# A hybrid attention block: linear attention's quotients moved into the neighbour attention's program, the gate through a hyperbolic tangent, the mixing in two operations

## The chip, the cores and the metric

The program runs on one core of one Trainium2 chip. The metric is the device time of one execution in microseconds (us). The engines are named as the profile names them: PE (TensorE, matrix products), PEld (its weight loads, which can lie beside PE), DVE (VectorE), ACT (ScalarE), POOL (GpSimd) and SP (SyncE, which issues transfers here). "L507" is line 507 of the kernel before.

## What is computed

The reference is a chain of four blocks on one sequence of 2048 rows of 128 numbers, all in float32: a hybrid attention (changed here), a feed-forward block with its own local attention, a second attention, and the feed-forward block again. The first block, with `h` the normalised input:

```python
q, k = elu(h @ wq_lin + bq_lin) + 1, elu(h @ wk_lin + bk_lin) + 1
kv  = einsum('bsd,bse->bde', k, h @ wv_lin + bv_lin)
lin = einsum('bsd,bde->bse', q, kv) / (einsum('bsd,bd->bs', q, k.sum(axis=1))[..., None] + 1e-06)
win = window_attention(h @ wq_loc + bq_loc, ...)      # 16 heads of 8, 32 neighbours on either side
gate = sigmoid(maximum(concatenate([lin, win, h]) @ wg1 + bg1, 0) @ wg2 + bg2)
out = gate * lin + (1 - gate) * win
x = x + norm(x) + (out @ wo + bo)                      # the block's result is added to its own input
```

## The kernel before

The program is a row of stages. Each is a block of its own in which every engine gets its instructions in written order and waits on semaphores by hand; a stage begins when all engines have left the one before. The first block's stages are two normalisations (`anz`, `anh`), `a_project_phase` (names with `ap_`), a small addition (`add_phase`), `a_band_phase` (`aw_`, called the band stage here) and `a_gate_phase` (`ag_`, the gate stage). The rest of the program (`f0n`, `f0l`, `bn`, `by`, `bh`, `f1n`, `f1l`) is not touched.

The project stage leaves the summed key-value matrix `KV` (128x128) and the summed keys `KS` (the sums repeated over 128 columns), with the queries' features transposed in `qlinT` (128x2048).

The band stage goes over 16 tiles of 128 rows. For each tile PE makes scores (`score`, L486, into `psS`), DVE adds the bias and finds the negated maxima (`add` L540, `negate` L553; the first and the last tile also mask their outer edge, L545), ACT takes exponentials (L591), PE transposes them (`turn`, L495), DVE and ACT copy the transposed ones out (`keep`, L559 and L597), and PE weighs the values with them (`weigh`, L507: 64 small products, 128 recorded ones with their two passes, into `psO`). The last column of every head is its sum of weights. DVE inverts these (L564) and scales (`norm`, L567), PE transposes the result (`turn_out`, L515) and ACT copies it to `winT` (`finish`, L602). The order over tiles is written out by hand: in step i of DVE, `add` and `negate` of tile i, `keep` of tile i-1, `norm` of tile i-2; in step i of PE, `turn_out` of tile i-3, the second half of `turn` of tile i-1, `score` of tile i+1, the first half of `turn` of tile i, `weigh` of tile i-1. `psO` is one bank, so `weigh` waits for the `norm` of the tile before it.

The gate stage goes over four chunks of 512 rows: two products for numerator and denominator (L653, L654), the quotient in three DVE operations (`quotient`, L699 to L703) and a difference (L705), three products into `psG` (L659 to L662), a Relu on ACT, one product into `psH`, an exponential on ACT, five DVE operations for sigmoid and mixing (`mixed`, L710 to L718), four products with `wo` (L673), and two additions into `g.x` (`add`, L723 and L726). Every product in float32 is recorded as two passes, each with its weight load, and transposes as one.

Of the kernel before, what the change touches and what calls it, by code (L numbers as in the profile page):

```python
# [16 lines left out]
ALU = mybir.AluOpType  # L17
# [244 lines left out]
def a_project_phase(nc, g, hT, weights, ahead):  # L262
# [3 lines left out]
    with ExitStack() as ctx:  # L266
# [65 lines left out]
        def _(dve):  # L332
# [43 lines left out]
            dve.tensor_copy(g.KV[:], psA[:, 0:D]).then_inc(biased, 1)  # L376

            dve.tensor_copy(g.KS[:], psA[:, D:D + 1].broadcast_to([P, P])).then_inc(biased, 1)
# [36 lines left out]

class BiasSems:


    def __init__(self, sem):
# [13 lines left out]
        self.finished = sem("finished")  # L433

# [3 lines left out]
def a_band_phase(nc, g, k):  # L438
# [5 lines left out]
    with ExitStack() as ctx:  # L444
# [6 lines left out]
        rs = m.sb("rs", [P, 2, H])  # L451
        on = m.sb("on", [P, 2, D])
# [5 lines left out]
        out3 = psO[:, 0:H * (A_HD + 1)].rearrange("p (h d) -> p h d", h=H)  # L458
# [5 lines left out]
        def _(sp):  # L464
# [10 lines left out]
            for c in range(4):  # L475
                sp.wait_ge(k.v_moved[c], 80)

        @block.tensor
        def _(pe):
# [18 lines left out]
            def weigh(t):  # L498
# [3 lines left out]
                wait(pe, k.normed, t)  # L502
# [6 lines left out]
                last.then_inc(k.weighed, 1)  # L509

            def turn_out(t):

                pe.wait_ge(k.normed, t + 1)
                wait(pe, k.finished, t)
                pe.transpose(psW[:, 0:P], on[:, t % 2, :], g.ident[:]).then_inc(k.turned, 1)  # L515
# [17 lines left out]
        def _(dve):  # L533
# [28 lines left out]
            def norm(t):  # L562
# [4 lines left out]
                dve.tensor_tensor(on[:, t % 2].rearrange("p (h d) -> p h d", h=H), out3[:, :, 0:A_HD],  # L567
                                  bc(rs[:, t % 2], 2, A_HD), ALU.mult).then_inc(k.normed, 1)
# [16 lines left out]
        def _(act):  # L585
# [14 lines left out]
            def finish(t):  # L600
                act.wait_ge(k.turned, t + 1)
                act.copy(g.winT[:, t * P:(t + 1) * P], psW[:, 0:P]).then_inc(k.finished, 1)  # L602
# [14 lines left out]
def a_gate_phase(nc, g, hT, weights):  # L617


    with ExitStack() as ctx:  # L620
        m = Space(nc, ctx, "ag")
        wg1, wg2, wo, cols, bo = weights
        nbg2 = m.sb("nbg2", [P, 1])
        den = m.sb("den", [P, BANK])
        rden = m.sb("rden", [P, BANK])
        lin = m.sb("lin", [P, 2, BANK])
        g1 = m.sb("g1", [P, BANK])
        eg = m.sb("eg", [P, 2, BANK])
        e1 = m.sb("e1", [P, BANK])
        gate = m.sb("gate", [P, BANK])  # L630
        diff = m.sb("diff", [P, 2, BANK])
        gd = m.sb("gd", [P, BANK])
        mix = m.sb("mix", [P, 2, BANK])
        res = m.sb("res", [P, 4, D])
        psN = m.ps("psN", [P, 2, BANK])
        psD = m.ps("psD", [P, 2, BANK])
        psG = m.ps("psG", [P, BANK])
        psH = m.ps("psH", [P, BANK])
        psY = m.ps("psY", [P, BANK])
        bias_negated = m.sem("bias_negated")  # L640
        sums_done, quotient_step, lin_done = m.sem("sums_done"), m.sem("quotient_step"), m.sem("lin_done")
        diff_done, gate_in_done, relu_done = m.sem("diff_done"), m.sem("gate_in_done"), m.sem("relu_done")
        gate_out_done, exp_done, mix_step = m.sem("gate_out_done"), m.sem("exp_done"), m.sem("mix_step")
        mix_done, y_done, bo_added, x_updated = m.sem("mix_done"), m.sem("y_done"), m.sem("bo_added"), m.sem("x_updated")
        block = ctx.enter_context(nc.Block())
        NC = S // BANK

        @block.tensor
        def _(pe):
            def sums(c, s):  # L650
                cut = slice(c * BANK, (c + 1) * BANK)
                wait(pe, lin_done, c - 1)
                pe.matmul(psN[:, s, :], g.KV[:], g.qlinT[:, cut], start=True, stop=True)  # L653
                pe.matmul(psD[:, s, :], g.KS[:], g.qlinT[:, cut], start=True, stop=True).then_inc(sums_done, 1)  # L654

            def gate_in(c, s):
                cut = slice(c * BANK, (c + 1) * BANK)
                wait(pe, relu_done, c)
                pe.matmul(psG[:], wg1[:, 1, :], g.winT[:, cut], start=True, stop=False)  # L659
                pe.matmul(psG[:], wg1[:, 2, :], hT[:, c * BANK:(c + 1) * BANK], start=False, stop=False)  # L660
                pe.wait_ge(lin_done, c + 1)
                pe.matmul(psG[:], wg1[:, 0, :], lin[:, s, :], start=False, stop=True).then_inc(gate_in_done, 1)  # L662

            def gate_out(c, s):
                pe.wait_ge(relu_done, c + 1)
                wait(pe, exp_done, c)
                pe.matmul(psH[:], wg2[:], g1[:], start=True, stop=True).then_inc(gate_out_done, 1)

            def project(c, s):
                pe.wait_ge(mix_done, c + 1)  # L670
                wait(pe, bo_added, c)
                for j in range(4):
                    last = pe.matmul(psY[:, j * D:(j + 1) * D], mix[:, s, j * P:(j + 1) * P], wo[:], start=True, stop=True)  # L673
                last.then_inc(y_done, 1)

            pipeline(pe, NC, [(sums, 0), (gate_in, 1), (project, 2), (gate_out, 1)])

        @block.scalar
        def _(act):
            act.wait_ge(bias_negated, 1)  # L680

            def gates(c, s):
                act.wait_ge(gate_in_done, c + 1)
# [1333 lines left out]
```

## Time and profile before

| | us |
|---|---|
| three runs | 2492.36, 2492.56, 2495.14; median 2492.56 |
| the profiled execution: its time | 2495.97 |
| its span, from the first to the last instruction | 2494.2 |
| around the span | 1.8 |
| mean granted TensorE clock, as a share of full speed | 0.949 |
| busy: PE, DVE, ACT, POOL | 2207.2, 1898.8, 1727.3, 1597.8 |

Starts are counted from the beginning of the span. The band stage lies at 87.6 to 202.0, the gate stage at 202.0 to 258.6. A row of a timeline gives the start, the duration, engine, line, operation, output and inputs, how many instructions are merged (x), and in brackets the idle time of the engine ahead of it with what ended it.

### The profile page before, as it was taken

Reading aid. Unit: us, or ns where it says so; the run is one execution under the profiler, and the core shown is the slowest. Engines: PE = TensorE matmul, PEld = TensorE weight load, DVE = VectorE, ACT = ScalarE, POOL = GpSimd, SP = SyncE. Lnnn points to the kernel's source line nnn. Section 1 sums busy time; section 2 is a strip of 40 time slices with the busy share of each in tenths; the row PEclk is TensorE's granted clock in tenths of the full one; section 3 lists DMA queues with packets and bytes.
Section 4 is the critical chain, followed back from the end, with each engine's and each line's share of the span. In section 5 each row is a group of like instructions: output and inputs, shape, how many; then the busy total and the mean of one; then the engine's idle time right before and its main releaser. Section 6 shows DMA issues by size and latency. Waiting matters only on the chain. (4 is left out here: it accounts for less than half of the span.)

```text
span 2494.2 us, 45962 instructions
## 1 busy us (share of the span) xinstructions
PE 2207.2 (88%) x16472; PEld 1167.6 (47%) x16472; DVE 1898.8 (76%) x2676; ACT 1727.3 (69%) x3665; POOL 1597.8 (64%) x990
## 2 busy tenths in 40 slices
PE   3687579988967999999999999999999958898797
PEld 1463248746843333333333333333333314686487
DVE  6777877796766777787877877778788649778776
ACT  2682588698734777777777777777777748877885
POOL 3000572293213998999989999899999978425722
PEclk9888789999977999999999999999999979999999
DMA  2100102002000000000000000000000000110020
GB/s 72 44 4 1 29 22 64 15 2 53 19 24 1 1 1 1 1 1 1 1 1 1 1 1 1 1 1 1 1 1 1 1 19 11 44 42 15 21 50 18
DMA packets 35526, 36.38 MB, mean 15 GB/s; under 512 B 12948, under 2 KB 24360, under 8 KB 35304
## 3 DMA queue, kind: packets, MB, share of 16 engines
q1 hardware_dynamic: 35304, 33.45, 5.5%
q8 instruction: 135, 2.21, 0.4%
q14 instruction: 87, 0.71, 0.1%
HBM read 12.99 MB, written 1.05 MB: 6 GB/s over the span
## 5 line engine op out<-in xcount | busy, mean ns | idle before, releaser
L1659 POOL TENSOR_TENSOR bh_acc<-bh_acc,bh_pt 128x1024 f32<-128x1024 f32 x448 | 1059.2, 2364 | 106.7 <-ACT bh_pt L1894 50.5
L1796 DVE TENSOR_REDUCE bh_mx<-bh_psM 128x2 f32<-128x1024 f32 x512 | 622.2, 1215 | 249.6 <-PE bh_psM L1692 249.6
L1894 ACT ACTIVATE bh_pt<-bh_psS 128x1024 f32<-128x1024 f32 x512 | 496.9, 1022 | 275.7 <-PE bh_psS L1707 274.8
L1719 PE MATMUL bh_psO<-bh_pt,bh_v 128*64 128x512 f32 x2048 | 495.7, 605 | 0.0
L1707 PE MATMUL bh_psS<-bh_qT,bh_kT 64*128 64x512 f32 x2048 | 484.2, 591 | 1.4 <-ACT bh_psS L1882 1.4
L1882 ACT COPY bh_psS<-bh_row 128x1024 f32<-128x1024 f32 x321 | 324.9, 1030 | 0.0
L1692 PE MATMUL bh_psM<-bh_kr,bh_qr 64*128 64x512 f32 x1024 | 268.1, 518 | 20.9 <-DVE bh_mx L1796 16.5
L1707 PEld LDWEIGHTS bh_psS<-bh_qT,bh_kT 64*128 64x128 f32 x2048 | 193.8, 186 | 142.3 <-issue 94.7
L1829 DVE COPY bh_psS<-bh_row 128x1024 f32<-128x1024 f32 x191 | 232.7, 1219 | 30.1 <-ACT bh_pt L1894 30.0
L1692 PEld LDWEIGHTS bh_psM<-bh_kr,bh_qr 64*128 64x128 f32 x1024 | 105.0, 186 | 307.0 <-issue 302.4
L1719 PEld LDWEIGHTS bh_psO<-bh_pt,bh_v 128*64 128x64 f32 x2048 | 124.3, 136 | 221.4 <-issue 203.0
L1808 DVE RECIPROCAL bh_psW<-bh_psW 128x128 f32<-128x128 f32 x128 | 121.5, 953 | 25.9 <-PE bh_psW L1730 25.9
L1276 ACT ACTIVATE f0l_part<-f0l_ps,f0l_nb,f_rn 128x128 f32<-128x128 f32 x256 | 113.4, 465 | 20.7 <-DVE f0l_nb L1388 20.7
L1276 ACT ACTIVATE f1l_part<-f1l_ps,f1l_nb,f_rn 128x128 f32<-128x128 f32 x256 | 113.4, 464 | 18.7 <-DVE f1l_nb L1388 18.7
L1655 POOL TENSOR_TENSOR bh_acc<-bh_pt 128x1024 f32<-128x1024 f32 x32 | 75.7, 2364 | 67.6 <-ACT bh_pt L1894 67.6
L206 POOL TENSOR_SCALAR f0n_var<-f0n_var 128x4 f32<-128x4 f32 x4 | 1.5, 380 | 178.9 <-DVE f0n_var L191 178.9
L1007 POOL TENSOR_TENSOR f0l_part<-f0l_part,f0l_rs 128x512 f32<-128x512 f32 x32 | 33.3, 1041 | 122.6 <-DVE f0l_rs L1397 122.6
L1007 POOL TENSOR_TENSOR f1l_part<-f1l_part,f1l_rs 128x512 f32<-128x512 f32 x32 | 33.3, 1041 | 120.6 <-DVE f1l_rs L1397 120.6
L994 POOL TENSOR_TENSOR f_rn<-f1l_ssc,g_mhalf 128x16 f32<-128x16 f32 x32 | 93.6, 2926 | 2.7
L994 POOL TENSOR_TENSOR f_rn<-f0l_ssc,g_mhalf 128x16 f32<-128x16 f32 x32 | 93.6, 2926 | 2.7
L1058 PE MATMUL f0l_ps<-f_wqkv,f0l_qhT 128*128 128x512 f32 x128 | 64.1, 624 | 17.7 <-DVE f0l_part L1374 15.7
L591 ACT ACTIVATE aw_probs<-aw_biased,aw_nb 128x96 f32<-128x96 f32 x256 | 73.1, 369 | 9.0 <-DVE aw_nb L553 9.0
(309 smaller groups left out, 4073.4 us busy)
## 6 DMA issues: line engine op xcount, KB each, us to landing
f0l_rot<-f_V SPq DMA_DIRECT2D x64, 128.0 KB, 2.4
f1l_rot<-f_V SPq DMA_DIRECT2D x64, 128.0 KB, 2.4
f_wqkv<-in_wqkv SPq DMA_DIRECT2D x4, 768.0 KB, 4.3
g_tab<-in_tables SPq DMA_DIRECT2D x1, 2048.0 KB, 9.3
f_w<-in_w SPq DMA_DIRECT2D x4, 341.0 KB
a_v<-a_v SPq DMA_DIRECT2D x8, 144.0 KB, 2.7
f_fwo<-in_fwo SPq DMA_DIRECT2D x4, 256.0 KB
out_x<-g_x SPq DMA_DIRECT2D x1, 1024.0 KB, 5.1
```

What stands on the lines that cost most here:

```text
L994: pool.tensor_tensor(g.rn[:, t, :], ssc[:], bc(g.mhalf[:, 0], 1, 2 * H), ALU.pow).then_inc(kq.rn_done, 1)
L1276: last = act.activation(probs[:, u % 2, h, :], psS[u % 2][:, h % 2, h // 2 * P:(h // 2 + 1) * P], ACT.Exp, bias=nb[:, u % 2, h:h + 1], sca ...
L1655: pool.tensor_tensor(acc[:, j % 2], pt[:, (n - 1) % RING], pt[:, n % RING], ALU.add)\
L1659: pool.tensor_tensor(acc[:, j % 2], acc[:, j % 2], pt[:, n % RING], ALU.add).then_inc(k.summed, 1)
L1692: last = pe.matmul(psM[:, h, :], qr[half[h], j % 3, q * P:(q + 1) * P], kr[half[h], group(j) % 2, c * BANK:(c + 1) * BANK], start=True, st ...
L1707: last = pe.matmul(psS[:, 2 * (n % 2) + h, :], kT[half[h], group(j) % 2, kt * P:(kt + 1) * P], qT[half[h], j % 3, :], start=False, stop=Tr ...
L1719: last = pe.matmul(psO[half[h], :], v[:, kt, gr * B_HD:(gr + 1) * B_HD], pt[:, n % RING, h, :], start=kt == 0, stop=kt == KEYS - 1)
L1796: dve.tensor_reduce(mx[:, j % 2, q, :, c], psM[:], axis=AX.X, op=ALU.max).then_inc(k.topped, 1)
L1808: dve.reciprocal(psW[:, cut], psW[:, cut]).then_inc(k.inverted, 1)
L1829: dve.tensor_copy(psS[:, 2 * (n % 2):2 * (n % 2) + 2, :], row[:, j % 2]).then_inc(k.filled_dve, 1)
L1882: act.copy(psS[:, 2 * (n % 2):2 * (n % 2) + 2, :], row[:, j % 2]).then_inc(k.filled_act, 1)
L1894: act.activation(pt[:, n % RING], psS[:, 2 * (n % 2):2 * (n % 2) + 2, :], ACT.Exp).then_inc(k.exped, 1)
```

## The change

Three things are done at once.

*Quotients per tile.* `KV` becomes 144 columns wide: columns 0 to 7 zero, column 8 the summed keys, 9 to 15 zero, 16 to 143 the key-value matrix. In the band stage `weigh` gets one more product, the tile's `qlinT` columns with this `KV`, whose denominator falls into the sum column of a seventeenth "head" of `psO`; a product of a row of ones with 1e-6 is added onto it. DVE inverts 17 columns rather than 16 and makes a second scaled tile, PE transposes both in `turn_out`, and ACT copies both out, into `wlT`.

*Gate.* sigmoid(z) is written as (1 + tanh(z/2)) / 2: ACT takes Tanh with scale 0.5 and half the bias. Mixing is (tanh + 1) * diff and then 0.5 * that + win, two DVE operations. POOL makes the differences `diff` at the start of the gate stage.

*Order.* POOL adds `bo` into `g.x` during the band stage, in four pieces, so that one addition a chunk is left at the end. In the gate stage `psG`, `psH`, `psY`, `g1`, `gd` get two buffers each, and the loop order on PE is `gate_in` of chunk i, `gate_out` of i-1, `project` of i-2.

```diff
 # project stage
+            pool.memset(g.KV[:], 0.0).then_inc(ones_set, 1)
+            pool.memset(g.eps[:], 1e-6).then_inc(ones_set, 1)
-            dve.tensor_copy(g.KS[:], psA[:, D:D + 1].broadcast_to([P, P])).then_inc(biased, 1)
+            dve.tensor_copy(g.KV[:, L_AT:L_AT + D], psA[:, 0:D]).then_inc(biased, 1)
+            dve.tensor_copy(g.KV[:, A_HD:A_HD + 1], psA[:, D:D + 1]).then_inc(biased, 1)
 # band stage
+            pool.memset(one[:], 1.0).then_inc(k.made, 1)
+            for c in range(4):
+                pool.tensor_tensor(g.x[:, four, :], g.x[:, four, :], bc(bo[:], 1, 4), ALU.add).then_inc(k.made, 1)
...
-                wait(pe, k.normed, t)
+                wait(pe, k.normed, 2 * t)
...
+                pe.matmul(psO[:, at_lin:at_lin + L_AT + D], g.qlinT[:, t * P:(t + 1) * P], g.KV[:], start=True, stop=True)
+                pe.matmul(out3[:, H, A_HD:A_HD + 1], one[:], g.eps[:], start=False, stop=True,
+                          skip_group_check=True).then_inc(k.weighed, 1)
...
-                pe.transpose(psW[:, 0:P], on[:, t % 2, :], g.ident[:]).then_inc(k.turned, 1)
+                for i in range(2):
+                    last = pe.transpose(psW[:, i * P:(i + 1) * P], on[:, t % 2, i, :], g.ident[:])
...
+                dve.tensor_scalar(on[:, t % 2, 1], psO[:, at_lin + L_AT:at_lin + L_AT + D], rs[:, t % 2, H:H + 1], None,
+                                  ALU.mult).then_inc(k.normed, 1)
 # gate stage
+                pool.tensor_tensor(diff[:, c, :], g.wlT[:, 1, chunk(c)], g.wlT[:, 0, chunk(c)], ALU.subtract)\
...
-                act.activation(eg[:, s, :], psH[:], ACT.Exp, bias=nbg2[:], scale=-1.0).then_inc(exp_done, 1)
+                act.activation(tg[:, c % 2, :], psH[:, c % 2, :], ACT.Tanh, bias=hbg2[:], scale=0.5).then_inc(tanh_done, 1)
...
-                dve.tensor_scalar(den[:], psD[:, s, :], 1e-6, None, ALU.add).then_inc(quotient_step, 1)
-                dve.reciprocal(rden[:], den[:]).then_inc(quotient_step, 1)
...
-                dve.reciprocal(gate[:], e1[:]).then_inc(mix_step, 1)
...
+                dve.scalar_tensor_tensor(gd[:, c % 2, :], tg[:, c % 2, :], 1.0, diff[:, c, :], ALU.add, ALU.mult)\
...
+                dve.scalar_tensor_tensor(mix[:, c % 2, :], gd[:, c % 2, :], 0.5, g.wlT[:, 0, chunk(c)], ALU.mult, ALU.add)\
...
+                dve.tensor_tensor(g.x[:, four, :], g.x[:, four, :], psY[:, c % 2, :].rearrange("p (t d) -> p t d", t=4),
```

What PE does in the band stage between two tiles' weighing, before (the rows give line, operation, output, moving and stationary tile, output shape, count):

```order
L507 MATMUL aw_psO<-a_v,aw_pts 32x9 x64
L515 MATMUL aw_psW<-g_ident,aw_on 128x128
L495 MATMUL aw_psT<-g_ident,aw_probs 96x128 x8
L486 MATMUL aw_psS<-a_klocT,a_qm 128x96 x16
L495 MATMUL aw_psT<-g_ident,aw_probs 96x128 x8
```

The same place of PE now:

```order
L522 MATMUL aw_psO<-a_v,aw_pts 32x9 x64
L524 MATMUL aw_psO<-a_KV,a_qlinT 128x144
L527 MATMUL aw_psO<-a_eps,aw_one 128x1
L535 MATMUL aw_psW<-g_ident,aw_on 128x128 x2
L510 MATMUL aw_psT<-g_ident,aw_probs 96x128 x8
L501 MATMUL aw_psS<-a_klocT,a_qm 128x96 x16
L510 MATMUL aw_psT<-g_ident,aw_probs 96x128 x8
```

Two products and a second transpose now stand between the weighing and the next tile's transposes; nothing else has moved. On DVE in the gate stage, before, one turn of the loop in its middle:

```order
L710 TENSOR_SCALAR ag_e<-ag_eg 128x512
L712 RECIPROCAL ag_gate<-ag_e 128x512
L715 TENSOR_TENSOR ag_gd<-ag_gate,ag_diff 128x512
L718 TENSOR_TENSOR ag_mix<-ag_gd,a_winT 128x512
L699 TENSOR_SCALAR ag_den<-ag_psD 128x512
L701 RECIPROCAL ag_rden<-ag_den 128x512
L703 TENSOR_TENSOR ag_lin<-ag_psN,ag_rden 128x512
L705 TENSOR_TENSOR ag_diff<-ag_lin,a_winT 128x512
L723 TENSOR_TENSOR ag_res<-ag_psY,a_bo 128x512
L726 TENSOR_TENSOR g_x<-g_x,ag_res 128x512
```

DVE in the gate stage now, from its first instruction on:

```order
L738 TENSOR_SCALAR ag_hbg<-a_gate_cols 128x1
L725 SCALAR_TENSOR_TENSOR ag_gd<-ag_tg,ag_diff 128x512
L729 SCALAR_TENSOR_TENSOR ag_mix<-ag_gd,a_wlT 128x512
L725 SCALAR_TENSOR_TENSOR ag_gd<-ag_tg,ag_diff 128x512
L729 SCALAR_TENSOR_TENSOR ag_mix<-ag_gd,a_wlT 128x512
L735 TENSOR_TENSOR g_x<-g_x,ag_psY 128x512
```

Ten operations a chunk have become three. ACT in the gate stage now, all of it, with the Relus (`ag_g`) and the tangents (`ag_tg`); no table load stands among them, and none stood there before:

```order
L706 ACTIVATE ag_g<-ag_psG,a_gate_cols 128x512 x2
L711 ACTIVATE ag_tg<-ag_psH,ag_hbg 128x512
L706 ACTIVATE ag_g<-ag_psG,a_gate_cols 128x512
L711 ACTIVATE ag_tg<-ag_psH,ag_hbg 128x512
L706 ACTIVATE ag_g<-ag_psG,a_gate_cols 128x512
L711 ACTIVATE ag_tg<-ag_psH,ag_hbg 128x512 x2
```

The Relu of the next chunk now stands ahead of the tangent of this one, where Relu and exponential of one chunk stood side by side.

## Rows read from the trace of the kernel before

**Rows 1.** Length, busy PE, PEld, DVE, ACT, POOL, clock, DMA: band, gate, two feed-forwards.

```profile
87.60:202.00 114.40, 90.75 (x2832) 74.81 (x2832) 87.64 (x132) 87.62 (x304) 0.00 (x0) 0.84 0.10 26
202.00:258.60 56.60, 36.09 (x80) 17.08 (x80) 47.33 (x41) 5.50 (x8) 0.00 (x0) 0.74 0.00 0
271.80:703.10 431.30, 378.98 (x3776) 280.43 (x3776) 338.23 (x673) 343.15 (x1123) 209.79 (x226) 0.96 0.12 27
2055.50:2484.90 429.40, 377.24 (x3776) 278.73 (x3776) 338.21 (x673) 343.14 (x1123) 209.82 (x226) 0.97 0.12 27
```

**Rows 2.** Groups by line, DVE in the gate stage: busy us, mean ns, idle before.

```profile
L712 DVE RECIPROCAL ag_gate<-ag_e 128x512 f32<-128x512 f32 x4 | 13.4, 3354 | 0.1
L705 DVE TENSOR_TENSOR ag_diff<-ag_lin,a_winT 128x512 f32<-128x512 f32 x4 | 2.8, 692 | 0.1
```

**Rows 3.** Timeline of the gate stage: its first products, one hand-over each way, its end.

```profile
203.89 1.91 PE L654 MATMUL ag_psD<-a_qlinT,a_KS 128*128 128x512 f32 x2
205.60 1.14 PE L653 MATMUL ag_psN<-a_qlinT,a_KV 128*128 128x512 f32 x2
206.57 1.02 PE L654 MATMUL ag_psD<-a_qlinT,a_KS 128*128 128x512 f32 x2
207.43 1.02 PE L659 MATMUL ag_psG<-a_winT,a_wg 128*128 128x512 f32 x2
210.70 1.12 PE L662 MATMUL ag_psG<-ag_lin,a_wg 128*128 128x512 f32 x2 [1.39 <-DVE ag_lin L703]
211.92 0.69 ACT L684 ACTIVATE ag_g<-ag_psG,a_gate_cols 128x512 f32<-128x512 f32 x1 [10.17 <-PE ag_psG L662]
212.66 2.08 PE L667 MATMUL ag_psH<-ag_g,a_wg 128*128 128x512 f32 x2 [0.84 <-ACT ag_g L684]
255.05 2.07 PE L673 MATMUL ag_psY<-a_wo,ag_mix 128*128 128x128 f32 x8 [6.08 <-DVE ag_mix L718]
257.16 0.69 DVE L723 TENSOR_TENSOR ag_res<-ag_psY,a_bo 128x512 f32<-128x512 f32 x1 [2.16 <-PE ag_psY L673]
```

**Rows 4.** The same between the first `add` of neighbouring tiles, twice.

```profile
142.20:147.70 5.50, 5.39 (x177) 4.45 (x177) 5.37 (x9) 5.05 (x19) 0.00 (x0) 0.80 0.01 3
154.10:162.90 8.80, 6.70 (x178) 5.80 (x178) 5.49 (x9) 5.75 (x22) 0.00 (x0) 0.72 0.03 6
```

**Rows 5.** Timeline of PE, band stage: first and last of five stops inside weighing.

```profile
103.78 0.33 PE L507 MATMUL aw_psO<-a_v,aw_pts 96*32 96x9 f32 x9 [1.69 <-issue]
173.20 0.31 PE L507 MATMUL aw_psO<-a_v,aw_pts 96*32 96x9 f32 x16 [2.06 <-issue]
```

**Rows 6.** Timeline, nearest rows to the added work: DVE and PE of the project stage, PE of the band.

```profile
46.71 0.29 DVE L343 TENSOR_TENSOR ap_kb<-ap_psX,a_rows 128x128 f32<-128x128 f32 x1 [0.62 <-POOL a_v L303]
46.92 0.28 DVE L344 TENSOR_TENSOR ap_vb<-ap_psX,a_rows 128x128 f32<-128x128 f32 x1
60.77 0.39 PE L314 MATMUL ap_psA<-ap_vb,ap_kf 128*128 128x129 f32 x2
60.99 0.81 PE L309 MATMUL ap_psX<-a_w,a_hT 128*128 128x384 f32 x2
131.99 1.04 PE L495 MATMUL aw_psT<-g_ident,aw_probs 128*96 128x128 f32 x8
```

**Rows 7.** Groups by line, copies of ACT in the band stage.

```profile
L597 ACT COPY aw_pts<-aw_psT 96x512 f32<-96x512 f32 x32 | 18.5, 577 | 17.9 <-PE aw_psT L495 17.9
L602 ACT COPY a_winT<-aw_psW 128x128 f32<-128x128 f32 x16 | 4.0, 253 | 4.1 <-PE aw_psW L515 4.1
```

**Rows 8.** Timeline, POOL beside DVE: project stage, addition, first mask of the band stage.

```profile
38.27 7.80 POOL L301 MEMSET a_v<- 128x9216 f32 x1
38.39 7.70 DVE L335 TENSOR_SCALAR ap_shift<-ap_gain,a_cols 128x4 f32<-128x4 f32 x1
84.50 1.26 POOL L258 TENSOR_TENSOR g_x<-g_x,a_z 128x512 f32<-128x512 f32 x1 [37.82 <-ACTq L248]
90.76 0.20 DVE L545 TENSOR_SCALAR aw_biased<-aw_biased 128x64 f32<-128x64 f32 x1
```

More of the change, by code:

```diff
@@ L413, in _ @@
                     query_exp(i // 4, (i // 4) % 2)
+L_AT = 2 * A_HD
 class BiasSems:
@@ L648, in _ @@
+        def _(pool):
+            for c in range(NC):
+                pool.tensor_tensor(diff[:, c, :], g.wlT[:, 1, chunk(c)], g.wlT[:, 0, chunk(c)], ALU.subtract)\
+                    .then_inc(diff_done, 1)
         @block.tensor
         def _(pe):
[L650 to L664, printed above, removed]
+            def gate_in(c):
+                wait(pe, relu_done, c - 1)
+                pe.matmul(psG[:, c % 2, :], wg1[:, 1, :], g.wlT[:, 0, chunk(c)], start=True, stop=False)
+                pe.matmul(psG[:, c % 2, :], wg1[:, 2, :], hT[:, chunk(c)], start=False, stop=False)
+                pe.matmul(psG[:, c % 2, :], wg1[:, 0, :], g.wlT[:, 1, chunk(c)], start=False, stop=True)\
+                  .then_inc(gate_in_done, 1)
@@ L665, in gate_out, with project @@
+            def gate_out(c):
                 pe.wait_ge(relu_done, c + 1)
-                wait(pe, exp_done, c)
-                pe.matmul(psH[:], wg2[:], g1[:], start=True, stop=True).then_inc(gate_out_done, 1)
-            def project(c, s):
+                wait(pe, tanh_done, c - 1)
+                pe.matmul(psH[:, c % 2, :], wg2[:], g1[:, c % 2, :], start=True, stop=True).then_inc(gate_out_done, 1)
+            def project(c):
                 pe.wait_ge(mix_done, c + 1)
-                wait(pe, bo_added, c)
+                wait(pe, x_updated, c - 1)
@@ L672, in project @@
                 for j in range(4):
-                    last = pe.matmul(psY[:, j * D:(j + 1) * D], mix[:, s, j * P:(j + 1) * P], wo[:], start=True, stop=True)
+                    last = pe.matmul(psY[:, c % 2, j * D:(j + 1) * D], mix[:, c % 2, j * P:(j + 1) * P], wo[:],
+                                     start=True, stop=True)
                 last.then_inc(y_done, 1)
-            pipeline(pe, NC, [(sums, 0), (gate_in, 1), (project, 2), (gate_out, 1)])
+            for i in range(NC + 2):
+                if i < NC:
+                    gate_in(i)
+                if 1 <= i <= NC:
+                    gate_out(i - 1)
+                if 2 <= i:
+                    project(i - 2)
@@ L690, in _ @@
-            pipeline(act, NC, [(gates, 1)])
+                wait(act, gated, c - 1)
+                act.activation(tg[:, c % 2, :], psH[:, c % 2, :], ACT.Tanh, bias=hbg2[:], scale=0.5).then_inc(tanh_done, 1)
+            act.wait_ge(bias_halved, 1)
+            for i in range(NC + 1):
+                if i < NC:
+                    relu(i)
+                if 1 <= i:
+                    tanh(i - 1)
         @block.vector
         def _(dve):
-            dve.tensor_scalar(nbg2[:], cols[:, 1:2], -1.0, None, ALU.mult).then_inc(bias_negated, 1)
@@ L729, in _ @@
-            pipeline(dve, NC, [(quotient, 0), (add, 2), (mixed, 1)])
+                four = slice(4 * c, 4 * c + 4)
+                dve.tensor_tensor(g.x[:, four, :], g.x[:, four, :], psY[:, c % 2, :].rearrange("p (t d) -> p t d", t=4),
+                                  ALU.add).then_inc(x_updated, 1)
+            dve.tensor_scalar(hbg2[:], cols[:, 1:2], 0.5, None, ALU.mult).then_inc(bias_halved, 1)
+            for i in range(NC + 1):
+                if i < NC:
+                    mixed(i)
+                if 1 <= i:
+                    update(i - 1)
```

114 lines of the change are left out of this document (49 added, 65 removed).

## The prediction

> **What bounds the kernel now.** The page's engine lines say little here: nine tenths of the span belong to stages that the change doesn't touch. So I read the busy time by stretch first. The band stage takes 114.4 us with DVE and ACT busy 87.6 us each and PE 90.8: no engine is full, which means that either they wait for each other in turns or the limit changes from tile to tile. The gate stage takes 56.6 us with DVE busy 47.3: there DVE is the limit, and the reader should see that PE is busy 36.1 us of it at a mean granted clock of 0.74, that is in part at the lower level, 1.2 GHz [rows 1]. The groups by line say what fills DVE there: the reciprocal of a 128x512 tile costs 3.35 us, the other full-width operations about 0.69 [rows 2]. L701 is a second group of four such reciprocals, so 8 x 3.35 = 26.8 us of 47.3 are reciprocals.
>
> For the band stage I cut the timeline at the first `add` of each tile. A tile without a stop in PE takes 5.5 us with DVE busy 5.37 of it: DVE is the limit. A tile with a stop takes 8.8 us with DVE busy 5.49 [rows 4]. The stops are of one kind: in the middle of a weighing PE idles some 2 us with nothing to wait for ("issue"). There are five, in tiles 0, 3, 5, 8 and 10, from 103.78 to 173.20 [rows 5]. A tile after one is PE's: PE restarts late, and its next scores make DVE wait.
>
> **The change part by part.** *Gate stage.* I rebuild it from its own rows. In float32 a 512-column product is two passes. Before, passes 3, 5, 7 and 9 start at 203.89, 205.60, 206.57 and 207.43: 0.855 us a pass at the lower clock, 0.43 at the full one, with the rise at about the fifth pass [rows 3]. Now passes 1 to 6 are `gate_in` of chunk 0, so the seventh starts at 206.57 again. From the last pass to the reader it takes 0.36 us more (two passes from 210.70, the Relu at 211.92: 1.22 - 0.86); an ACT result reaches PE 0.74 us after its start (211.92 to 212.66) [rows 3]. DVE's two operations on a chunk take 0.72 each, the 0.69 of a two-input 512-element row [rows 2] and a wait. With these steps, all on the clock of before:
> Relu 0 at 206.9; `gate_in` 1 from 206.6 to 209.15; `gate_out` 0 to 210.0; tangent 0 at 210.4; mixing 0 done at 212.6. PE goes on: `gate_in` 2 to 212.6, `gate_out` 1 to 213.45, `project` 0 (8 passes of 128 columns, as long as two of 512, 0.86) to 214.3, `gate_in` 3 to 216.9, `gate_out` 2 to 217.75, `project` 1 to 218.6, `gate_out` 3 to 219.45. From here ACT and DVE set the end: tangent 3 at 219.8, DVE busy with mixing 2 to 220.3, an update, then mixing 3 from 221.0 to 222.5. `project` 3 starts at 222.5. I take its hand-over at the lower clock, because PE has by then had gaps of about one microsecond: 2.11, as from 255.05 to 257.16 [rows 3], so the last update runs from 224.6 to 225.3. At the full clock it would be 224.6. I take 225.0, against 258.6 now: **-33.6 us**. POOL's four differences cost 1.26 each at most [rows 8], 5.0 together, and are wanted only at 211.1; without that cover they would add these 5.0. The halved bias, one small DVE operation, is wanted at 206.9, which covers it even if POOL holds it back for all four. The bounds: 2 us better if nothing is late, and if PE stayed at the lower clock throughout: 32 passes at 0.855, 4 projections at 1.7 and the same end of 2.8, 37 us instead of 23, a gain of only 20.
>
> *PE in the band stage.* Each tile gets a 128x144 product, a one-column product and a transpose. The nearest row of the first is a product of 129 columns: its two passes let the next product start 0.22 us later at the full clock [rows 6], so 0.24 for 144. The one-column product has two passes with full weight loads and hardly any columns; it costs something between nothing and two transposes of 0.13 (8 in 1.04 [rows 6]), and I take 0.15, as the load is the same. The transpose is 0.12. Together 0.5 us a tile at the full clock, 1.0 at the lower.
>
> *DVE and ACT in the band stage.* DVE gets a 128x128 operation reading `psO`; like pieces follow each other every 0.21 us (46.71 to 46.92 [rows 6]). The inversion gets one column in sixteen more, nothing to speak of. ACT's copy doubles to 256 columns: between 253 ns for 128 and 577 for 512 that is +0.11 [rows 7].
>
> *Their sum over tiles.* In the eleven tiles whose limit is DVE, 0.21 lies on the path and PE's 0.5 lies in PE's idle time: 2.3. In the five behind a stop PE's work is back to back with both clocks in it: 0.7 each, 3.5; DVE's 0.21 lies in DVE's wait for scores. At the end the last weighing, inversion, transpose and copy are a plain chain: 0.7 of PE, 0.2 of DVE, 0.1 of ACT, 1.0. `weigh` now waits for a `norm` that ends 0.21 later; queued behind it on PE is the next tile's transposing, but the half `turn` and the scores ahead of it take over a microsecond, so nothing waits.
>
> *POOL in the band stage.* Four additions of 512 elements, 1.26 each at most, run from about 87.7 to 92.7. They matter if they hold DVE back. Rows show that they can: a DVE operation on 128x4 elements lasted 7.70 us beside a POOL fill of 7.80 [rows 8]. In the band only the edge masks are that kind (an operation with SBUF as its only input, 0.20 us at 90.76 [rows 8], and a second one of tile 0 some 2 us later). Bounds: nothing, or one POOL operation ahead of each, 2.5. I take half an operation once, 0.6.
> The Trainium skill ("SBUF — State Buffer", "Who interferes with whom") has it that VectorE and GpSimd hold a shared port pair for a whole instruction, the second one blocking fully, which fits the 7.70. By it both masks may wait for a whole addition, and the sum below would be 1.9 worse.
>
> *The band's price*: 2.3 + 3.5 + 1.0 + 0.6 = **+7.4 us**, with bounds from about 3 (all but the DVE-bound tiles hidden) to 20 (PE sets every tile at the lower clock: 16 x 1.2 and the end).
>
> *Elsewhere.* In the project stage POOL's two small fills come behind the fill that DVE waits for and have the rest of the stage to hide in; one 128x128 copy gives way to a one-column copy. Nothing. Code behind the change moves in memory: the same feed-forward code takes 431.3 and 429.4 us at its two places [rows 1], so I allow 2 us either way.
>
> *Sum*: -33.6 + 7.4 = -26.2. The profiled execution took 2495.97, so 2469.8 by its own time; it lies 3.4 above the median of the runs, 2492.56. Measured against that median: **2466.4 us**.
>
> **The rivals.** *Stops in every tile* (slower). The stops come from getting instructions into PE: no releaser, always inside the weighing, the densest code. Each tile's PE code grows by 5 products on 177, under 3%, and its places shift against the stops. A tile with a stop costs 8.8 - 5.5 = 3.3 us more [rows 4]. If all sixteen had one, 11 x 3.3 = 36 more, and the kernel would be slower: 2466.4 + 36 = 2503. It decides from eight more stops on (26.2 / 3.3). Against it: five in sixteen tiles over a like code, spread evenly, not in a run.
> By the Trainium skill ("Runtime: NRT & Kernel Launch", "Instruction fetch mechanics") crossing a block of instructions is mostly hidden; the five stops of some 2 us say otherwise here [rows 5], and the measurement decides. By the page no tile would gain a stop; it leaves the sum alone.
> *The gate stage stays at the lower clock.* For it: a mean of 0.74 now. Against it: the lower clock in that stage goes with PE's waits for mixing, up to 6.08 us [rows 3], and these are what goes; PE would work some 17 of 23 us. Then 2466.4 + 13.6 = 2480.
> *The band pays in every tile.* For it: DVE, ACT and PE are each busy over three quarters, so little slack is anyone's. 12 to 13 us more: 2479.
> *The band hides it.* PE idles 24 us of the stage [rows 1], a shifted code may stop once or twice less: 6 to 8 us better, 2459.
> *That the tangent needs a table load* between it and the Relu is ruled out by the order of ACT.
>
> **How the numbers follow.** My forecast with its neighbourhood (2461 to 2473): 0.62. Band paying in every tile 0.13, gate at the lower clock 0.12, band hidden 0.09, stops in every tile 0.03, something that undoes the gain otherwise 0.01. All but the last two end below 2487.5. A measurement of this kernel tells about 0.2%, 5 us, from no change. So faster 0.95, same 0.02, slower 0.03. The range takes in the band's bounds and most of the lower clock's case: 2458 to 2480.
>
> **What would show it.** Gate stage near 23 us, PE's clock there above 0.85, no DVE operation over 0.75 us, the last update about 2.1 after the last mixing. Band stage near 122 us, tiles without a stop about 5.7 us, five or so stops. Masks of tile 0 no longer 0.20 us, or starting late. I am wrong if the number of stops changes by three or more, if PE limits the tiles without a stop, or if PE's clock falls in the middle of the gate stage.

## The result

The changed kernel takes 2483.26 us (median of five runs, 2481.43 to 2484.98) where the kernel before took 2494.50 beside it: a ratio of 0.9959 [0.9945, 0.9973]. It is faster, but by 11 us and not by 26; the forecast's range ended at 2480. The profiled execution took 2481.65, its span is 2479.9, 14.3 shorter than before; the medians lie only 11.2 apart, since the profiled execution before lay 1.5 above 2494.50 and this one 1.6 below 2483.26. One execution of a later kernel (shift_64) took 4809.21 us, in a slow state, and is in none of the ratios; all others were in the fast state. The same windows as before, in the changed kernel (length, busy PE, PEld, DVE, ACT, POOL, granted clock, DMA; band, gate, two feed-forwards):

```profile
87.00:221.20 134.20, 106.62 (x2912) 87.99 (x2912) 93.39 (x149) 89.90 (x304) 5.09 (x5) 0.82 0.09 22
221.20:243.70 22.50, 20.10 (x64) 10.51 (x64) 8.08 (x13) 5.58 (x9) 4.93 (x4) 0.90 0.00 1
256.90:687.40 430.50, 380.65 (x3776) 281.51 (x3776) 338.15 (x673) 343.17 (x1123) 209.79 (x226) 0.96 0.12 27
2041.20:2470.60 429.40, 377.12 (x3776) 278.64 (x3776) 338.17 (x673) 343.17 (x1123) 209.80 (x226) 0.97 0.12 27
```

Against [rows 1] the gate stage went from 56.6 to 22.5 (-34.1), the band stage from 114.4 to 134.2 (+19.8). These two are the whole difference of the spans; the feed-forwards are the same within 1 us. So the question is the band stage: 19.8 us instead of 7.4.

*The gate stage* went as worked out. Its DVE groups (busy us, mean ns, idle before) and its end:

```profile
L729 DVE SCALAR_TENSOR_TENSOR ag_mix<-ag_gd,a_wlT 128x512 f32<-128x512 f32 x4 | 2.8, 692 | 0.1
L725 DVE SCALAR_TENSOR_TENSOR ag_gd<-ag_tg,ag_diff 128x512 f32<-128x512 f32 x4 | 2.8, 690 | 13.2 <-ACT ag_tg L711 13.2
...
241.03 0.69 DVE L729 SCALAR_TENSOR_TENSOR ag_mix<-ag_gd,a_wlT 128x512 f32<-128x512 f32 x1
...
242.97 0.69 DVE L735 TENSOR_TENSOR g_x<-g_x,ag_psY 128x512 f32<-128x512 f32 x1 [0.65 <-PE ag_psY L689]
```

The eight reciprocals of 3.35 us [rows 2] are gone, nothing on DVE is above 0.70, and the last update starts 1.94 after the last mixing.

*The band stage.* A timeline of one tile that no stop touches, in the changed kernel:

```profile
181.90 1.18 ACT L614 ACTIVATE aw_probs<-aw_biased,aw_nb 128x96 f32<-128x96 f32 x4
182.02 0.51 PE L524 MATMUL aw_psO<-a_KV,a_qlinT 128*128 128x144 f32 x2
182.47 0.38 PE L527 MATMUL aw_psO<-a_eps,aw_one 1*128 1x1 f32 x2
182.77 0.44 PE L535 MATMUL aw_psW<-g_ident,aw_on 128*128 128x128 f32 x2
183.05 1.04 PE L510 MATMUL aw_psT<-g_ident,aw_probs 128*96 128x128 f32 x8
183.68 0.58 ACT L620 COPY aw_pts<-aw_psT 96x512 f32<-96x512 f32 x1 [0.60 <-PE aw_psT L510]
184.12 0.69 DVE L580 COPY aw_pts<-aw_psT 96x512 f32<-96x512 f32 x1 [0.45 <-PE aw_psT L510]
184.17 2.23 ACT L614 ACTIVATE aw_probs<-aw_biased,aw_nb 128x96 f32<-128x96 f32 x8
186.45 0.64 PE L510 MATMUL aw_psT<-g_ident,aw_probs 128*96 128x128 f32 x4 [0.42 <-ACT aw_probs L614]
187.02 1.26 PE L522 MATMUL aw_psO<-a_v,aw_pts 96*32 96x9 f32 x128
188.21 0.39 PE L524 MATMUL aw_psO<-a_KV,a_qlinT 128*128 128x144 f32 x1
```

The reader is to go round a loop here. The product with `KV` starts at 182.02, the one-column product 0.45 later, `turn_out` after another 0.30, the second half of `turn` after 0.28; ACT has waited for it (0.60 at 183.68), copies, and only then takes the eight exponentials of the next tile (184.17); PE has waited for those (0.42 at 186.45), transposes them, weighs, and is at the product with `KV` again at 188.21. That is 6.19 us, and every step of it waits for the one before: PE's added work lies on this loop. DVE waits too (0.45 at 184.12); it no longer sets the tile. Between the first `add` of neighbouring tiles, at the full clock and at the lower one:

```profile
130.44:136.63 6.19, 5.69 (x183) 4.73 (x184) 5.64 (x10) 5.59 (x20) 0.00 (x0) 1.00 0.01 3
163.72:173.01 9.29, 9.29 (x183) 7.96 (x184) 5.74 (x9) 5.59 (x20) 0.00 (x0) 0.50 0.02 5
```

The tile without a stop in [rows 4] took 5.5 with DVE busy 5.37. The 19.8 us add up by the starts of `add`: the first period (tile 0 to 1) went from 5.28 to 7.10, +1.8; the other fourteen from 92.7 to 102.6, +9.9; and from the last tile's first `add` to the end of the stage from 14.0 to 22.1, +8.1.

The first period is POOL's: its four additions lay at 87.48 to 92.41, and the first mask beside them, 0.20 us before [rows 8], took 2.02:

```profile
87.48 4.93 POOL L491 TENSOR_TENSOR g_x<-g_x,a_bo 128x512 f32<-128x512 f32 x4
...
90.45 2.02 DVE L566 TENSOR_SCALAR aw_biased<-aw_biased 128x64 f32<-128x64 f32 x1
...
94.43 0.20 DVE L566 TENSOR_SCALAR aw_biased<-aw_biased 128x64 f32<-128x64 f32 x1
```

At the end of the stage stand two stops of the kind of [rows 5]. Before, none lay there:

```profile
209.79 0.24 PE L522 MATMUL aw_psO<-a_v,aw_pts 96*32 96x9 f32 x6 [1.73 <-issue]
...
217.24 0.50 PE L522 MATMUL aw_psO<-a_v,aw_pts 96*32 96x9 f32 x22 [2.52 <-issue]
```

In or behind four of the six stops the granted clock falls to 0.5 of full speed, the level of 1.2 GHz. After the stop of 1.79 that ended at 157.56 it stayed there to about 174.5, with PE recorded as busy all the time:

```profile
158.00:160.00 2.00, 2.00 (x13) 1.69 (x9) 0.00 (x0) 0.00 (x0) 0.00 (x0) 0.50 0.04 8
160.00:162.00 2.00, 2.00 (x16) 1.60 (x15) 0.27 (x1) 1.13 (x4) 0.00 (x0) 0.50 0.00 0
162.00:164.00 2.00, 2.00 (x34) 1.82 (x31) 1.41 (x5) 2.00 (x8) 0.00 (x0) 0.50 0.00 0
```

Below, "half clock" is the time that a kernel's band stage spends at the lower level from 99 us to its end, each window of one microsecond counted by its granted clock, so to about 1 us. It was 26.9 us before and is 37.7 now.

### The profile page after: what moved, and what is told of

Its sections match the earlier page's. It is cut to its first block and busy times, and to the rows that moved or that the text cites. A ratio compares the mean times of both kernels' runs of the same rounds, so it can differ in the third digit from the quotient of the medians.

```text
span 2479.9 us, 46085 instructions
## 1 busy us (share of the span) xinstructions
PE 2209.9 (89%) x16536; PEld 1176.2 (47%) x16536; DVE 1865.0 (75%) x2664; ACT 1729.9 (70%) x3665; POOL 1607.8 (65%) x1001
```

## The experiments

Two theories stood against each other. **Work**: PE's added products are in every tile's loop, DVE's slack or not. **Place**: the stops come where PE's instructions cross a multiple of 256 (counted over the records of PE and PEld from the first, each of the five stops over 1 us before and the six now lies at a number 256 n + 193 or 194), so longer code only moves them, and the band got longer by bad luck. The band lengths below run from the stage's first product to its last transpose: 113.8 before, 133.5 in the changed kernel. "Tile" is the usual period of tiles that no stop touches, at or near the full clock; right behind a stop one can differ (5.66 at 147.65 in the changed kernel). Ratios are to the kernel before, run beside it.

Band, tile and half clock are read from one execution of each kernel, and executions of one kernel differ: those of the kernel before beside shift_64 lay between 2489.87 and 2498.20 us, and the stages behind the gate, which no run touches, took 2231.7 to 2238.0 in these traces. A few microseconds between two bands or two medians are therefore no property of the code yet.

| kernel | us | ratio, interval | tile | band | half clock |
|---|---|---|---|---|---|
| before | 2494.50 | 1 | 5.43 | 113.8 | 26.9 |
| changed | 2483.26 | 0.9959 [0.9945, 0.9973] | 6.19 | 133.5 | 37.7 |
| masks_first | 2480.26 | 0.9938 [0.9925, 0.9952] | 6.19 | 134.5 | 44.5 |
| early_product | 2472.62 | 0.9908 [0.9895, 0.9922] | 5.66 to 5.89 | 126.5 | 37.5 |
| no_eps | 2465.56 | 0.9880 [0.9867, 0.9894] | 5.65 to 5.89 | 116.7 | 13.9 |
| quot_in_gate | 2471.77 | 0.9908 [0.9895, 0.9922] | 5.39 | 112.6 | 24.1 |
| shift_64 | 2489.07 | 0.9975 [0.9966, 0.9984] | 6.19 | 144.4 | 75.0 |
| shift_128 | 2487.47 | 0.9974 [0.9960, 0.9988] | 5.66 to 6.47 | 141.0 | 54.9 |
| double_eps | 2488.01 | 0.9972 [0.9960, 0.9984] | 6.42 | 143.0 | 64.7 |
| early_masks | 2472.57 | 0.9910 [0.9896, 0.9924] | 5.65 to 5.88 | 125.4 | 35.8 |
| before_shift_48 | 2494.86 | 0.9989 [0.9979, 0.9998] | 5.39 | 110.7 | 21.7 |
| before_shift_96 | 2497.04 | 1.0002 [0.9994, 1.0011] | 5.39 | 116.4 | 29.9 |
| after_shift_48 | 2489.47 | 0.9970 [0.9959, 0.9981] | 6.19 | 141.8 | 69.5 |
| early_shift_48 | 2473.34 | 0.9901 [0.9886, 0.9915] | 5.65 to 5.88 | 126.9 | 40.9 |
| no_eps_shift_48 | 2471.99 | 0.9896 [0.9882, 0.9911] | 5.65 to 5.91 | 126.4 | 27.3 |
| after_shift_96 | 2485.67 | 0.9955 [0.9942, 0.9969] | 6.19 | 139.4 | 56.5 |
| eps_on_act | 2467.27 | 0.9882 [0.9868, 0.9896] | 5.65 to 5.83 | 119.7 | 22.7 |
| eps_on_dve | 2464.89 | 0.9872 [0.9858, 0.9886] | 5.85 | 121.8 | 32.5 |

**masks_first** holds POOL's additions back behind tile 0's masks:

```diff
             pool.memset(one[:], 1.0).then_inc(k.made, 1)
+            pool.wait_ge(k.edged, 2)
```

> The changed kernel with one edit: POOL's four additions of bo wait until both edge masks of tile 0 are done on DVE. In the changed kernel the first mask lasted 2.02 us where it lasted 0.20 before, and the first tile's period was 7.10 us where it was 5.28. Theory A (POOL's additions hold the mask, and the mask lies on the path): the mask is back at 0.20, the first period near 5.3, the band stage 1.8 us shorter, the kernel 1.8 us faster than the changed one, about 12.9 us below the kernel before. Rival (the hold is made good later, since stops and clock set the stage's length): mask 0.20, but the stage's length as in the changed kernel, within 0.5 us.

The mask takes 0.20 us again and the first period 5.28. The band is no shorter for it in this trace, 134.5: the lower clock covers 44.5 us instead of 37.7. The ratios, 0.9938 and 0.9959, have intervals that overlap, so the times don't tell whether the 1.8 us are gained.

**early_product** issues the two linear products between the first two quarters of the next tile's `turn`, where PE waits for exponentials:

```diff
                 if i < NT:
                     turn(i, 0)
+                if 1 <= i <= NT:
+                    linear(i - 1)
+                if i < NT:
                     turn(i, 1)
```

> The changed kernel with one edit: the product with KV and the 1e-6 product of a tile are issued between the two halves of the next tile's first transposes, where PE waits for ACT, and not behind the weighing. Amount of work as before the edit. Theory A (in tiles without a stop the 0.75 us of these two products lies on a loop weighing, transposes, copies, norm, add, exponentials, transposes, that was about as long as DVE's own work): such tiles go from 6.19 us to 5.6 to 5.8, what DVE needs, the stage gets some 7 us shorter, the kernel about 18 us below the kernel before. Rival B (the amount of PE work or the clock sets it, wherever it stands): the tiles stay at 6.1 to 6.2 and the kernel at 11 below. Rival C (stops in PE by the place of its code set it): tiles without a stop stay at 6.19, and what changes is the number of stops.

Tiles without a stop fall to 5.66 to 5.89 with the same instructions in another order: the place on the loop was the price. The products now start during what was a wait:

```profile
166.23 0.64 PE L510 MATMUL aw_psT<-g_ident,aw_probs 128*96 128x128 f32 x4 [0.23 <-ACT aw_probs L621]
166.70 0.47 PE L516 MATMUL aw_psO<-a_KV,a_qlinT 128*128 128x144 f32 x2
167.11 0.38 PE L519 MATMUL aw_psO<-a_eps,aw_one 1*128 1x1 f32 x2
167.42 0.64 PE L510 MATMUL aw_psT<-g_ident,aw_probs 128*96 128x128 f32 x4
```

**no_eps** leaves out the one-column product:

```diff
-                pe.matmul(out3[:, H, A_HD:A_HD + 1], one[:], g.eps[:], start=False, stop=True,
-                          skip_group_check=True).then_inc(k.weighed, 1)
```

> The changed kernel without the one-column product that adds 1e-6 to the denominator: this part of the computation is left out. In the changed kernel it stood 0.31 us on PE behind each weighing. Theory A (PE's added work behind the weighing is on the loop of every tile): tiles without a stop go from 6.19 to about 5.9 us, the stage gets 16 x 0.3 = 5 us shorter, the kernel about 16 us below the kernel before. Rival B (PE has idle time in such tiles, a third of a microsecond more or less is absorbed): 6.19 stays. Since four instructions a tile are gone, the stops move too; that may add or take up to 5 us either way and is told from the rest by the periods of tiles without one.

It gains 17.7 us where 5 were expected. Tiles go to 5.65, where DVE is the limit again (busy 5.55 of 5.65), or behind a stop to 5.88 and 5.89, with DVE still waiting 0.14 for PE; from weighing to weighing PE takes 5.74 in both kinds (142.84 to 148.58 and 174.21 to 179.95). The half clock goes to 13.9 us:

```profile
173.24:178.89 5.65, 5.24 (x180) 4.40 (x180) 5.55 (x11) 5.50 (x20) 0.00 (x0) 1.00 0.01 3
```

**quot_in_gate** keeps the new gate stage and POOL's additions, but the band stage and the quotients per chunk (three DVE operations, two products) of the kernel before; `psH` has one buffer, and each tangent follows its own Relu.

```diff
-                pe.matmul(psO[:, at_lin:at_lin + L_AT + D], g.qlinT[:, t * P:(t + 1) * P], g.KV[:], start=True, stop=True)
...
+                pe.matmul(psD[:], g.KS[:], g.qlinT[:, chunk(c)], start=True, stop=True)
...
+                dve.reciprocal(rden[:], den[:]).then_inc(rden_done, 1)
```

> One part of the change undone: linear attention's numerators, denominators and quotients are made per chunk in the gate stage as in the kernel before, project and band stage are those of before, but POOL still adds bo in the band stage, and the gate keeps tangent, two-operation mixing, POOL's differences and the double buffers. Theory A (the band stage's 19.8 us more are the quotients' work plus POOL's hold of 1.8): the band stage is back to about 116, the gate stage goes from 22.5 to about 36 us (DVE gets 4.8 us a chunk: a reciprocal of 3.35 and two operations of 0.69, partly beside the rest), the kernel about 6 us faster than the changed one, 17 below the kernel before. Rival C (code placement and stops are what the band stage lost, not the work): the band stage keeps part of the 19.8 although its work is that of before, and the kernel is no faster than the changed one.

From its first product to the start of its last update the gate takes 35.4, and the band 112.6: the tangent, the two-operation mixing, POOL's part and the buffers that are left bring 2471.77, more than the whole change. In the traces, moving the quotients into the band bought 14 us in the gate (35.4 to 21.4) and cost 21 in the band.

**shift_64** and **shift_128** move PE's code by waits that are already met:

```diff
+                for _ in range(64 if i == 0 else 0):
+                    pe.wait_ge(k.scored, 1)
                 if i < NT:
                     turn(i, 0)
```

> The changed kernel with 64 waits on PE that are already met, put in where PE waits for the first exponentials of the band stage anyway. Nothing is computed differently; only PE's later instructions lie 64 places further on. Theory of place (stops come where PE's instructions cross a multiple of 256, and the lower clock follows a stop): the steady tiles stay at 6.19 us, but the stops fall in other tiles or other products, and the stage's length moves by 3 us or more from 133.5, either way (the stretch at half clock, about 38 us of the stage after the first tile, moves with it). Theory of work (the band is longer only because each tile has more to do): stage 133.5 within 1.5 us, the same total of half clock, time 2483.

> The same with 128 waits. Theory of place: stops in other places than with 64 and with none, steady tiles at 6.19 us, stage length other than 133.5 by 3 us or more, either way; the tail's two stops (208 and 215 us) gone or moved. Theory of work: 133.5 within 1.5 us (plus up to 2 if 128 waits do not fit into PE's wait for the first exponentials), time 2483.

The bands are 144.4 and 141.0, but the waits were not hidden: in shift_64 the first transpose starts after 1.98 us of "issue", in shift_128 after 5.42.

```profile
98.72 0.42 PE L510 MATMUL aw_psT<-g_ident,aw_probs 128*96 128x128 f32 x1 [1.98 <-issue]
```

So shift_128 tells little. In shift_64 some 9 us of band remain, but that trace is of its slowest execution but for the one of 4809.21 (2493.36, median 2489.07), and its ratio's interval overlaps the changed kernel's: it speaks for place only weakly. The later shifts stand between the scores of tiles 0 and 1, where PE waits anyway, 5.05 us in the changed kernel and 3.23 in the kernel before.

**double_eps** issues the one-column product twice:

```diff
+                for _ in range(2):
+                    last = pe.matmul(out3[:, H, A_HD:A_HD + 1], one[:], g.eps[:], start=False, stop=True,
...
```

> The one-column product of 1e-6 issued twice per tile (2e-6 is added instead of 1e-6). If PE's chain sets the tiles without a stop, each grows by the product's own 0.31 us, 6.19 to 6.50, and the stage by about 5 us. If such a tile is set by a loop through PE, ACT and DVE in which the product also delays a hand-over, as taking it out (0.54 a tile) suggests, 6.7. If DVE set it, as I forecast, 6.19 unchanged. Stops move too, since 32 instructions are added, so the stage length alone does not tell; the tiles without a stop do.

The second copy adds 0.23 us on PE (the pair lies between 135.47 and 136.01, the single one took 0.31), and the tile from weighing to weighing grows by just that, from 6.19 to 6.42 (133.84 to 140.26):

```profile
133.84 1.26 PE L522 MATMUL aw_psO<-a_v,aw_pts 96*32 96x9 f32 x128
...
135.47 0.60 PE L528 MATMUL aw_psO<-a_eps,aw_one 1*128 1x1 f32 x4
136.01 0.44 PE L537 MATMUL aw_psW<-g_ident,aw_on 128*128 128x128 f32 x2
...
140.26 0.91 PE L522 MATMUL aw_psO<-a_v,aw_pts 96*32 96x9 f32 x88
```

This is the plainest evidence for work: the loop pays each microsecond that PE gets.

**early_masks** is early_product with POOL behind the masks:

```diff
+            pool.wait_ge(k.edged, 2)
...
+                if 1 <= i <= NT:
+                    linear(i - 1)
```

> The linear products ahead of the second half of the transposes, and POOL's additions behind tile 0's masks, in one kernel. If the two gains add: band 126.5 less 1.8, 124.7 us, time about 2470.8. If the mask's gain is given back to later stops and lower clock, as it was alone (44.5 us at half clock instead of 37.7): 126.5 or more, 2472.6 or more.

Band 125.4 against 126.5, ratio 0.9910 against 0.9908: a gain of 1.8 us at the end isn't seen here either, but the intervals, some 7 us wide, couldn't show one.

**before_shift_48, before_shift_96, after_shift_48, early_shift_48, no_eps_shift_48** and **after_shift_96** put such waits into four kernels:

```diff
             score(0)
+            for _ in range(48):
+                pe.wait_ge(k.scored, 1)
```

> The kernel before, with 48 waits on PE that are already met, between the scores of tile 0 and those of tile 1, where PE waits 5.05 us anyway (64 such waits took 1.98 us in an earlier run, so 48 take about 1.5). Nothing is computed differently; PE's later instructions lie 48 places further on. If the kernel before only happened to lie well (theory of place for the whole loss): band clearly longer than 113.8, by 5 us or more, so that part of the change's +19.8 is no cost of the change. If its band does not depend on the place: 113.8 within 2, time 2495.

> The same with 96 waits (about 4 us, still inside the wait of 5.05). Theory of place for the whole loss: band above 119. The other: 113.8 within 2, time 2495. If place matters but the kernel before lies neither well nor badly: one of the two longer and one shorter, by some us.

> The changed kernel with 48 waits at the same place, where they are hidden (64 and 128 waits put behind the scores of tile 1 had cost 2.0 and 5.4 us of their own). Theory of place: steady tiles 6.19, band other than 133.5 by 3 us or more, either way, with the stops in other tiles. Theory of work: 133.5 within 1.5, time 2483.

> The kernel with the linear products ahead of the second half of the transposes, and 48 hidden waits. Theory of place: tiles without a stop stay at 5.66 to 5.89, the band is other than 126.5 by 3 us or more, either way; if it is shorter this is the fastest kernel that computes everything, below 2470. Theory of work: 126.5 within 1.5, time 2472.6.

The kernel before doesn't lie especially well: its bands are 113.8, 110.7 and 116.4, its ratios within 0.2% of 1. In the last of these the 96 waits weren't hidden: PE's gap became 5.33 us where it was 3.23, and the first period 7.37 where it was 5.28, so about 2 of its 116.4 are the waits' own. So the theory that place makes the whole loss falls. early_shift_48 has a band of 126.9 against 126.5, as the theory of work said. The changed kernel's band moved, from 133.5 to 141.8, with the tile still 6.19 and the half clock at 69.5 us; its ratio moved from 0.9959 to 0.9970 only, and the intervals overlap.

> The kernel that leaves out the one-column product of 1e-6, with 48 waits that are already met between the scores of tile 0 and of tile 1, where PE waits anyway. If taking the product out of PE's chain is what gives the 17 us (theory of work): tiles without a stop 5.65, tail about 17, half clock after the first tile well below the changed kernel's 37.7 again, band 116.7 within 4, time 2466 within 3. If its instructions only happened to lie well (theory of place): tiles without a stop still 5.65, but band 122 or more and half clock near 38, time 2471 or more.

> The changed kernel with 96 such waits at the same place (48 gave a band of 141.8, none 133.5). If the changed kernel as it is lies well and its usual band is about 140: 136 to 145, time 2485 or more. If 48 was the odd one: 133.5 within 2, time 2483. Tiles without a stop 6.19 in both.

no_eps_shift_48 has a band of 126.4 and a time of 2471.99, as the theory of place said, though its half clock, 27.3, stays below 37.7. That trace is of the slowest of five executions, and the ratios, 0.9880 and 0.9896, have intervals that overlap. So how much of no_eps's 17 us of band is the product and how much the place or the execution, these two traces don't divide. Nor does the changed kernel's own 133.5 stand for all of its executions or placements: with 96 waits, hidden here, it is 139.4.

**eps_on_act** and **eps_on_dve** keep no_eps's program on PE and add 1e-6 on another engine, in place, so that everything is computed:

```diff
+                act.activation(out3[:, H, A_HD:A_HD + 1], out3[:, H, A_HD:A_HD + 1], ACT.Identity, bias=tiny[:])\
+                   .then_inc(k.raised, 1)
```

```diff
+                dve.tensor_scalar(out3[:, H, A_HD:A_HD + 1], out3[:, H, A_HD:A_HD + 1], 1e-6, None, ALU.add).then_inc(k.raised, 1)
+                dve.wait_ge(k.raised, t + 1)
                 dve.reciprocal(rs[:, t % 2, :], out3[:, :, A_HD]).then_inc(k.inverted, 1)
```

> The whole computation again, with PE's program exactly that of the kernel without the product of 1e-6; ACT adds 1e-6 to the sum in place, one 128x1 operation a tile, ahead of the exponentials of the next tile. ACT's work of a tile without a stop is about 5.55 now; the operation takes 0.2 to 0.25 more. Theory of work on PE alone: tiles 5.65 to 5.8 (ACT's sum), band 117 to 120, time 2466 to 2469, the fastest kernel that computes everything. If every engine's time counts in the loop: tiles 5.9, band 121 or more, 2470.

> The same with DVE adding 1e-6 in place ahead of the reciprocals, 0.2 a tile on the engine that sets the 5.65. Theory of work on PE alone, with DVE next: tiles 5.85, band 120 to 122, time about 2469; if the loop is already longer than DVE's sum: 5.65 to 5.7, 2466.

On ACT the tile stays at 5.65 to 5.83; on DVE it is 5.85, longer by the 0.2 that the operation takes there with its wait:

```profile
176.07:181.92 5.85, 5.43 (x180) 4.41 (x180) 5.71 (x12) 5.71 (x21) 0.00 (x0) 1.00 0.01 3
```

So without the product DVE sets the tile, with it PE's loop does. Both kernels beat the changed one by more than 15 us, at 2467.27 and 2464.89; their intervals overlap, so which is the better isn't settled.

## Why the prediction was wrong

*The step that failed* is "In the eleven tiles whose limit is DVE, 0.21 lies on the path and PE's 0.5 lies in PE's idle time". I had read from windows that DVE was busy 5.37 of 5.5 us and PE idle for 24 us of the stage [rows 1, 4], and took PE's idle time for slack. It was not: PE's idle moments are its waits for ACT's exponentials, and ACT's copies wait for PE; that loop, 6.19 us now, was by estimate about 5.3 us before (6.19 less the 0.45, 0.30 and one transpose of 0.14 that are new), 0.1 below DVE's 5.43. By this estimate all but 0.1 of PE's added work was on the path; early_product, double_eps and eps_on_dve show it from three sides.

The trace of the kernel before spoke against "eleven tiles whose limit is DVE". In twelve of its fifteen periods from `add` to `add` DVE waited for PE, 0.2 us or more; the tile of 5.5 in [rows 4] is one of the three without such a wait. So it was also in a tile without a stop, at the full clock, from 147.66 to 154.09 (6.43 us):

```profile
152.33 0.69 DVE L559 COPY aw_pts<-aw_psT 96x512 f32<-96x512 f32 x1 [0.23 <-PE aw_psT L495]
...
154.09 0.96 DVE L540 TENSOR_TENSOR aw_biased<-aw_psS,a_relb 128x768 f32<-128x768 f32 x1 [0.58 <-PE aw_psS L486]
```

*By terms*, the band stage missed by 12.4 us in the trace (19.8 - 7.4). The tiles are 4.1 of it (9.9 in place of 2.3 + 3.5), the end 7.1 (8.1 in place of 1.0), POOL 1.2 (1.8 in place of 0.6).

*Sizes.* The product with `KV` moves the next start by 0.45 where I took 0.24 from a product of 129 columns [rows 6]; the one-column product by 0.30 where I took 0.15. With the transpose 0.89 instead of 0.5. Without the one-column product behind it, the `KV` product moves the transposes by 0.35 and not 0.45.

*The end*, the largest miss, was forecast at 1.0, a plain chain, and came to 8.1: 4.25 are the two stops (1.73 and 2.52); the rest, by estimate, is two longer tiles in the pipeline (1.5) and a last weighing and turn at half clock. It is not only this trace's bad luck: from the last `add` to the last transpose it took 13.7 before, 21.7 here, 23.4, 24.9 and 24.3 in masks_first, after_shift_48 and after_shift_96, and 16.5 to 19.3 in the four kernels whose PE has no one-column product.

*POOL* was forecast at 0.6 and came to 1.8 in the first period. The first mask began at 90.45, beside POOL's third addition, and ended at 92.47, with the fourth; the second, at 94.43, came after POOL's end. The Trainium skill ("SBUF — State Buffer", "Who interferes with whom") has VectorE, in the modes that use both its port pairs, and GpSimd lock each other out of a shared pair for a whole instruction. By that the forecast's sum was to be 1.9 worse, and the trace agrees for the one mask that lay beside an addition (2.02 instead of 0.20), though the mask waited for more than one of them. Whether these 1.8 us reach the end of the kernel, masks_first and early_masks don't tell.

*Stops.* Their number stayed: six over one microsecond now, five before. What changed in these traces is the time at the lower clock behind them. The band stage crosses a multiple of 256 records some 23 times, and about one crossing in four is a stop of 1 to 2.5 us. By the Trainium skill ("Runtime: NRT & Kernel Launch", "Instruction fetch mechanics") crossing a block of 256 instructions is mostly hidden. The trace agrees in that most of the crossings are unseen here.

*What was right*: the gate stage (22.5 against "near 23", granted clock 0.90 against "above 0.85"), that nothing else moves, and the rival "the band pays in every tile". One sign of being wrong that I had named came: PE limits the tiles without a stop. That this rival's price, 12 to 13 us over the forecast, meets the profile's 12.4 is partly luck, as only 4.1 of it lie in the tiles. I gave it 0.13 because for and against it I had only busy shares. Following the loop through the timeline of one tile would have told.

*What is divided and what stays open.* With the one-column product on PE behind the weighing the bands are 133.5, 141.8 and 139.4, mean 138.2; with PE's program of no_eps 116.7, 126.4, 119.7 and 121.8, mean 121.1, which is about what I had forecast for the stage. The ratios say the same, 0.9955 to 0.9970 against 0.9872 to 0.9896, and no interval of one group reaches into the other. So a product of 0.30 us costs some 17 us in sixteen tiles. Its parts are an estimate. The tile's 0.30 to 0.54 makes 4.2 to 7.6 in fourteen periods. The half clock is on average 54.6 us with it and 24.1 without: a tile at half clock takes 9.29 instead of 6.19, so 30.5 us more of it lose about 30.5 x (1 - 6.19 / 9.29) = 10.2. Together 14 to 18, beside the measured 17. Why the clock comes back later when PE's loop is the limit isn't shown: PE was recorded as busy throughout 158 to 174 and the clock stayed at 0.5. Why one crossing stops PE and the next doesn't isn't shown either.

## What to carry to other kernels

An engine's idle share in a stage is no slack. Take one undisturbed period in the timeline, follow each wait to its releaser until you are back at the start, and add up that loop for every pair of engines; work added to an engine is hidden only up to the difference between its loop and the longest one. When such a loop is within a few per cent of the limit, put the new work where the engine waits (early_product) or on an engine whose loop is shorter (eps_on_act), and measure two or three placements of the code, and several executions of each, before calling a difference of 0.2% a property of the change.

## What the runs showed of the hardware

- A product with one row of weights and one column costs PE 0.30 us in such a chain, two thirds of a 128x144 product (0.45).
- In all eighteen traces every pause of PE in the band stage over 0.25 us that nothing released, but for the gaps of added waits, lies at a number 256 n + 193 or 194 of the records of PE and PEld; five to seven of them, 1.0 to 2.5 us each, are over 1 us, whatever the kernel.
- The granted clock can stay at half speed for some 17 us while PE's records are back to back (157.4 to 174.5 in the changed kernel); in the band stage before, from 99 us on, a stretch lasted 3.4 to 6.8 us.
- A wait that is already met costs PE some 0.055 us: from 64 to 128 of them the gap grew from 1.98 to 5.42, and 96 took 5.33.
